# Transformer layer with two expert FFNs: one program, dense down products in three fp32r terms, routing later in the block

## The edit

The down products are split like the up products: `product` now writes x1*silu(x2) over the silu buffer, ScalarE rounds it to `h_hi` (`rounds`), GpSimd subtracts to get `h_lo` (`lo`), and TensorE makes three fp32r terms for each of six inner tiles and four groups of tokens, with the loop over inner tiles outermost. The low parts of most of `w1` and of `w2` and the conversion of `tri` move to GpSimd. `h` and the transposed input `xT` have one buffer each instead of two. The counts of a block (`ranks`, `cum_out`) are made in the block itself after its second tile, and the later half of the routing of the next block comes after the last `product`. The three stages become parts of one block, where the next stage waits on semaphores of the one before. Expert 1 loads after the last up product, experts 2 and 3 after the last down product. Re-indented lines are left out of the diff below.

```diff
 def up(b, f):
-    need(pe, h_ready, b.i * FC + f - 1)
+    need(pe, prod_ready, b.i * FC + f - 1)
...
-def downs(b, q):
-    need(pe, out_ready, 2 * b.i + q - 1)
-    for t in range(2 * q, 2 * q + 2):
-        for f in range(FC):
-            ...
-            last = pe.matmul(down[q][:, (t % 2) * C:(t % 2 + 1) * C],
-                             hT[b.odd][:, f, t * P:(t + 1) * P], w2[:, f, :],
-                             start=(f == 0), stop=(f == FC - 1))
+def downs(b, parts):
+    if 0 in parts:
+        need(pe, out_ready, 2 * b.i)
+    for f in parts:
+        pe.wait_ge(h_ready, b.i * FC + f + 1)
+        for t in range(TPB):
+            for h, w in ((h_hi, w2_hi), (h_hi, w2_lo), (h_lo, w2_hi)):
+                last = pe.matmul(down[t // 2][:, (t % 2) * C:(t % 2 + 1) * C],
+                                 h[:, f, t * P:(t + 1) * P], w[:, f, :], ...)
...
 # TensorE, block b
     turn_x(b.plus(1)); up(b, 0); logits(b.plus(1))
-    for f in range(1, FC):
-        up(b, f)
-    ranks(b.plus(1))
-    downs(b, 0)
-    downs(b, 1)
+    up(b, 1)
+    ranks(b)
+    up(b, 2); up(b, 3); up(b, 4); up(b, 5)
+    downs(b, range(FC))
...
 # ScalarE, block b
     out_xT(b.plus(1))
-    silus(b, 0); split_xT(b.plus(1)); silus(b, 1); exps(b.plus(1))
-    for f in range(2, FC):
-        silus(b, f)
-    std_of(b.plus(2))
+    silus(b, 0); rounds(b, 0); split_xT(b.plus(1))
+    silus(b, 1); rounds(b, 1)
+    for f in range(2, FC - 1):
+        silus(b, f); rounds(b, f)
+    silus(b, FC - 1); std_of(b.plus(2)); rounds(b, FC - 1); exps(b.plus(1))
+def rounds(b, f):
+    act.wait_ge(prod_ready, b.i * FC + f + 1)
+    act.activation(h_hi[:, f, :], silu[f % 2][:], ACT.Copy).then_inc(h_hi_ready, 1)
...
 # GpSimd
+def lo(b, f):
+    pool.wait_ge(h_hi_ready, b.i * FC + f + 1)
+    pool.tensor_tensor(h_lo[:, f, :], silu[f % 2][:], h_hi[:, f, :].bitcast(F32), ALU.subtract).then_inc(h_ready, 1)
...
 # VectorE
 def product(b, f):
-    need(dve, down_ready, 2 * (b.i - 1))
-    dve.tensor_tensor(hT[b.odd][:, f, :], up1[f % 2][:], silu[f % 2][:], ALU.mult).then_inc(h_ready, 1)
+    dve.tensor_tensor(silu[f % 2][:], up1[f % 2][:], silu[f % 2][:], ALU.mult).then_inc(prod_ready, 1)
...
+    # block b
+    product(b, 0); route_a(b.plus(1))
+    product(b, 1); lo_xT(b.plus(1))
+    product(b, 2); cum_out(b)
+    product(b, 3); ln_stats(b.plus(2))
+    product(b, 4); product(b, 5)
+    route_b(b.plus(1)); ln_apply(b.plus(2)); route_c(b.plus(1)); route_d(b.plus(1)); out_sum(b)
-    # before: route_a to route_c and lo_xT after products 0 to 3,
-    # then ln_stats, cum_out(b.plus(1)), ln_apply and out_sum after product 5
...
 # attention, TensorE
+pe.wait_ge(src_weighed, E)
...
 # attention, at its end
+def wait_free(eng):
+    wait_taken(eng, ("proj", BATCH - 1, 1))
+    eng.wait_ge(out_kept, 16 * (BATCH - 1))
...
 def program(nc, a):
-    added = ffn(nc, "d1", ...)            # each with `with nc.Block() as block:` of its own
-    attention(nc, "at", x1, x2, a, held, added)
-    ffn(nc, "d2", ...)
+    first, added, weighed = ffn(nc, "d1", ...)
+    second, wait_free, kept = attention(nc, "at", x1, x2, a, held, added, weighed)
+    third, _, _ = ffn(nc, "d2", ..., wait_free=wait_free, src_kept=kept)
+    with nc.Block() as block:
+        @block.tensor
+        def _(pe):
+            first.on_tensor(pe); second.on_tensor(pe); third.on_tensor(pe)
+        ...
```

More of the change, by code:

```diff
@@ L129, in token_major, with sync, gpsimd, tensor @@
     return dram[bass.ds(i * BLK, BLK), :].rearrange("(t p) n -> p t n", p=P)
+class Stage:
+    def sync(self, part):
+        self.on_sync = part
+    def gpsimd(self, part):
+        self.on_gpsimd = part
+    def tensor(self, part):
+        self.on_tensor = part
+    def scalar(self, part):
+        self.on_scalar = part
+    def vector(self, part):
+        self.on_vector = part
 @dataclass
@@ L140 @@
     xln: object
-    xT: object
+    w1: object
     xT_hi: object
@@ new lines, in _, with settle, gather_cum, gather_x @@
+        @block.gpsimd
+        def _(pool):
+            if wait_free:
+                wait_free(pool)
+            st = Steps(pool, held)
+            st.step(pool.memset(zrow[:], 0.0))
+            st.step(pool.memset(brow[:], 1.0e9))
+            st.step(pool.memset(e_unused[:], 0.0))
+            pool.wait_ge(w1_hi_ready, 2)
+            for k in range(1, FC):
+                pool.tensor_tensor(w1_piece(w1_lo[:], [k]), w1_piece(w1, [k]), w1_piece(w1_hi[:], [k]).bitcast(F32),
+                                   ALU.subtract).then_inc(pool_set, 1)
+            pool.wait_ge(const_in, 16 * N_CONST)
+            pool.tensor_copy(tri[:], tri_f[:]).then_inc(pool_set, 1)
+            pool.wait_ge(w1_hi_ready, 3)
+            pool.tensor_tensor(w2_lo[:], w2[:], w2_hi[:].bitcast(F32), ALU.subtract).then_inc(pool_set, 1)
+            def settle():
+                st.settle()
+                st.step(pool.tensor_tensor(e_unused[:, 0:1], e_unused[:, 1:2], e_unused[:, 2:3], ALU.add))
+            st.settle()
+            def gather_cum(g):
+                pool.wait_ge(cum_idx_ready, g + 1)
+                need(pool, token_ready, g)
+                settle()
+                for j in range(CH):
+                    pool.indirect_dma_start(cum_rows[:, j, :], None, cumtab,
+                                            bass.IndirectOffsetOnAxis(ap=cum_idx[:, j:j + 1], axis=0))\
+                        .then_inc(cum_in, 16)
+            def gather_x(g):
+                pool.wait_ge(x_idx_ready, g + 1)
+                need(pool, e_turned, 2 * g)
+                need(pool, wy_ready, g)
+                settle()
+                for j in range(CH):
+                    pool.indirect_dma_start(x_rows[:, j, :], None, xtab,
+                                            bass.IndirectOffsetOnAxis(ap=x_idx[:, j:j + 1], axis=0))\
+                        .then_inc(x_rows_in, 16)
+            def add_y(g, k):
+                pool.wait_ge(y_ready, g * GRP + k + 1)
+                if k == 0:
+                    pool.wait_ge(y_idx_ready, g + 1)
+                if g == 0 and k == 0:
+                    for b in range(2):
+                        pool.wait_ge(out_kept[b], 16 * (NBLK // 2))
+                need(pool, y_added, 32 * (g * GRP + k))
+                settle()
+                for idx, rows in ((y_idx[g % 2], y[g % 2]), (yt_idx[g % 2], yt[g % 2])):
+                    pool.indirect_dma_start(acc, bass.IndirectOffsetOnAxis(ap=idx[:, k:k + 1], axis=0),
+                                            rows[:, k, :], None, compute_op=ALU.add).then_inc(y_added, 16)
+            def lo(b, f):
+                pool.wait_ge(h_hi_ready, b.i * FC + f + 1)
+                pool.tensor_tensor(h_lo[:, f, :], silu[f % 2][:], h_hi[:, f, :].bitcast(F32), ALU.subtract)\
+                    .then_inc(h_ready, 1)
+            def dense_turn(b, more):
+                lo(b, 0)
+                if not more:
+                    pool.wait_ge(pad_kept, 16 * 4)
+                    for k in range(2):
+                        pool.wait_ge(tables_kept[k], 48 * (NBLK // 2))
+                    gather_cum(0)
+                lo(b, 1)
+                lo(b, 2)
+                lo(b, 3)
+                if not more:
+                    gather_x(0)
+                lo(b, 4)
+                lo(b, 5)
+            pairs_loop(nc, pool, NBLK, dense_turn)
+            gather_cum(1)
+            def group(g, more):
+                if more >= 1:
+                    gather_x(g + 1)
+                if more >= 2:
+                    gather_cum(g + 2)
+                for k in range(GRP):
+                    add_y(g, k)
+            every_group(group)
+            if not load_next:
+                pool.wait_ge(y_added, 32 * E)
@@ L768, in _ @@
-                out_rows(0)
-                out_rows_tail(0)
-                def group(g, more):
-                    expert_silus(g, 0, 0)
-                    expert_silus(g, 0, 1)
-                    for k in range(1, GRP):
-                        expert_silus(g, k, 0)
-                        out_yT(g, k - 1)
-                        expert_silus(g, k, 1)
-                    if more:
-                        out_rows(g + 1)
-                    out_yT(g, GRP - 1)
-                    if more:
-                        out_rows_tail(g + 1)
@@ new lines, in turn @@
+                        rounds(b, f)
+                    out_xT(b.plus(1))
+                    split_xT(b.plus(1))
+                    exps(b.plus(1))
+                    std_of(b.plus(2))
+                    return
+                if more:
+                    out_xT(b.plus(1))
+                silus(b, 0)
+                rounds(b, 0)
+                if more == 1:
+                    exps(b.plus(1))
+                if more == 2:
+                    split_xT(b.plus(1))
+                silus(b, 1)
@@ new lines, in turn, with out_rows @@
+                rounds(b, 1)
+                for f in range(2, FC - 1):
+                    silus(b, f)
```

(203 more changed lines are left out.)

1911 lines of the change are left out of this document (869 added, 1042 removed).

## The program it belongs to

```python
# x: (16, 512, 256) float32, 8192 tokens of 256 channels
x = x + 0.5 * ffn(layernorm(x))
x = x + attention(layernorm(x))      # 16 heads, latent size 32, rotary, causal
x = x + 0.5 * ffn(layernorm(x))      # the same weights again

def ffn(x):
    shared = swiglu(x, shared_w1, shared_w2)   # 256 -> 2*768 -> 256, for every token
    gates = softmax(x @ wg.T)                  # 64 experts
    w, idx = top_k(gates, 8);  w = w / w.sum(-1)
    # each expert takes up to 160 tokens in token order; their outputs, times w, are added
    return shared + experts(x, idx, w)
def swiglu(x, w1, w2):
    x1, x2 = split(x @ w1.T, 2)
    return (x1 * silu(x2)) @ w2.T
```

## Where the time went without the edit

| what | value |
|---|---|
| time, median of 3 | 3629.01 us (3626.33 to 3634.24) |
| the profiled execution: its own time, its span | 3628.38 us, 3626.7 us |
| TensorE busy in the whole span | 3405.1 us (94%) |
| VectorE, ScalarE, GpSimd busy | 1757.8, 1241.4, 1420.0 us |
| dense part of d1, 60 to 420 us (360 us): TensorE, VectorE, ScalarE, GpSimd busy | 358.86, 188.63, 136.18, 0.00 us |
| the same in d2, 2480 to 2840 us | 358.45, 186.86, 132.37, 0.00 us |
| granted clock there | 1.00 of full speed |
| TensorE idle at the start of d1, longest waits | 9.6, 6.0, 3.5 us |
| TensorE idle at the start of attention, longest wait | 9.2 us |
| TensorE idle at the start of d2, longest waits | 13.2, 5.5, 3.5 us |

### One profiled run, no edit

One profiled execution on the slowest core, in us unless ns is written; L12 is line 12 of the kernel. 1 busy time (PEld: TensorE's weight loads), 2 busy tenths in 40 slices (PEclk: granted clock), 3 DMA queues, 4 the chain that ended last, 5 costly groups with the idle time before them and its releaser, 6 DMA issues. The chain is left out here.

```text
span 3626.7 us, 58627 instructions
## 1 busy us (share of the span) xinstructions
PE 3405.1 (94%) x21064; PEld 2878.7 (79%) x21064; DVE 1757.8 (48%) x5881; ACT 1241.4 (34%) x2160; POOL 1420.0 (39%) x1459
## 2 busy tenths in 40 slices
PE   7999999999999779899899999979999999999998
PEld 6888879999999646666666666648888889999998
DVE  5555533232332257777777677745555432333332
ACT  3333311111111135555555565543333311111111
POOL 0000024555554456666666566510000045555553
PEclk9999999999999779999999999989999999999999
DMA  3222258888887256556655655632222377788884
GB/s 123 71 73 77 78 195 289 268 263 265 266 264 267 38 127 148 146 140 149 153 139 142 150 145 143 149 110 79 78 78 78 92 268 265 262 266 266 264 269 136
DMA packets 270752, 614.57 MB, mean 169 GB/s; under 512 B 55792, under 2 KB 178736, under 8 KB 253360
## 3 DMA queue, kind: packets, MB, share of 16 engines
q1 hardware_dynamic: 233136, 553.71, 48.3%
q0 software_dynamic: 37376, 57.71, 8.3%
HBM read 404.02 MB, written 71.99 MB: 131 GB/s over the span
## 5 line engine op out<-in xcount | busy, mean ns | idle before, releaser
L594 PE MATMUL d_up<-d_e_xT,d_held_w 128*128 128x160 f32 x6144 | 866.4, 299 | 1.5 <-ACT d_e_xT L750 1.3
L594 PEld LDWEIGHTS d_up<-d_e_xT,d_held_w 128*128 128x128 f32 x6144 | 842.6, 190 | 3.6 <-issue 2.4
L455 POOL TENSOR_TENSOR d_e_unused<-d_e_unused 128x1 f32<-128x1 f32 x192 | 51.2, 267 | 1532.1 <-DVE d_cum_idx L904 983.4
L1796 DVE CUSTOM_DVE_ANT_0 at_ring<-at_ring,at_mask 128x512 f32<-128x512 f32 (+3 forms) x1024 | 491.0, 510 | 265.2 <-PE at_ring L1477 263.5
L955 DVE TENSOR_TENSOR d_e_hT<-d_up,d_e_silu 128x480 f32<-128x480 f32 x256 | 168.2, 657 | 864.7 <-ACT d_e_silu L759 864.6
L604 PE MATMUL d_down<-d_e_hT,d_held_w 128*128 128x160 f32 x3072 | 440.6, 300 | 6.0 <-DVE d_e_hT L955 2.0
L604 PEld LDWEIGHTS d_down<-d_e_hT,d_held_w 128*128 128x128 f32 x3072 | 423.3, 190 | 12.8 <-issue 12.8
L1630 ACT ACTIVATE at_prob<-at_score 128x512 f32<-128x512 f32 (+1 forms) x704 | 373.2, 561 | 127.1 <-PE at_score L1524 122.9
L759 ACT ACTIVATE d_e_silu<-d_up 128x480 f32<-128x480 f32 x256 | 146.3, 571 | 761.4 <-PE d_up L594 761.4
L1477 PE MATMUL at_ring<-at_stacks 96*128 96x512 f32 (+3 forms) x1024 | 322.9, 370 | 87.2 <-DMA at_stacks<-at_parts 61.3
L1477 PEld LDWEIGHTS at_ring<-at_stacks 96*128 96x128 f32 x1024 | 191.2, 205 | 246.4 <-DMA at_stacks<-at_parts 71.9
(11 more groups left out here) (204 smaller groups left out, 5163.9 us busy)
## 6 DMA issues: line engine op xcount, KB each, us to landing
d_held_w<-in_experts SPq DMA_DIRECT2D x128, 2304.0 KB, 10.1
at_stacks<-at_parts SPq DMA_DIRECT2D x768, 128.0 KB, 2.4
xtab<-d_xln SPq DMA_DIRECT2D x32, 512.0 KB, 3.4
at_rot_ks<-at_lat_k SPq DMA_DIRECT2D x128, 128.0 KB, 2.1
at_rot_qs<-at_lat_q SPq DMA_DIRECT2D x128, 128.0 KB, 2.1
d_xin<-in_x SPq DMA_DIRECT2D x16, 512.0 KB, 5.4
d_xres<-in_x SPq DMA_DIRECT2D x16, 512.0 KB, 4.6
x<-d_xout SPq DMA_DIRECT2D x16, 512.0 KB, 3.1
```

The lines of the kernel that those rows point to most:

```text
L594: last = pe.matmul(dst[:, j * CAP:(j + 1) * CAP], e_w1[k][:, c, o:o + P], e_xT[:, c, k, :], start=(c == 0), stop=(c == CC - 1))
L1796: last = dve.tensor_tensor_reduce(w[:, j * width:(j + 1) * width], w[:, j * width:(j + 1) * width], mask[:, BLK - width:BLK], -1.0, 3.0e38 ...
```

## Timing with the edit

The edit saved 0.71% of the run time.

The kernel after takes 3597.5 us (3590.95 to 3612.36, 6 runs) against 3626.64 us before (3618.74 to 3634.24, 6 runs beside it): a ratio of 0.9929, 95% interval [0.9905, 0.9953], 29 us less by the medians. The forecast was 76 us less. The profiled execution after took 3597.96 us, with a span of 3596.2 us against 3626.7.

What follows compares the result with a forecast made beforehand. TensorE was taken to bound the kernel in the dense parts. From 3629 us, less 73 for the down products, plus 13 for waiting transposes, less 16 at borders and first blocks, came 3553 us, range 3520 to 3595.

Steps and rivals of the forecast that it cites:

- TensorE bounds the dense part, and a shorter row of matmuls shortens the end: Dense parts: TensorE, busy 358.86 of 360 us, is the bound; shortening its row of matmuls shortens the end, 32 times over.
- 72 terms at a step of 0.114 us, 8.2 us for the row, 73 us in all: Down products of a block: 72 fp32r matmuls take 8.2 us instead of 10.46, 2.3 us less, 73 over 32 blocks.
- Rounding and subtraction fit beside the up products: Dense blocks: ScalarE's rounding, some 0.6 us a tile, and GpSimd's subtraction, about 1.2, fit beside 2.7 us of up products.
- 0.4 us a block for transposes behind routing and layer norm, 13 us: End of each dense block: the next transpose may wait for VectorE's routing and layer norm; 0.4 us allowed, 13 us added.
- The strongest risk of the forecast: Dense blocks: VectorE's tail holds each transpose back 4 us, adding 54 us, to about 3667 us; chance of slower 0.05.
- 16 us less at borders and first blocks: Some 3 us at the border to d2, as much or more at attention's start, and shorter count waits: 16 us less.
- the wait of 6.0 us for the counts: First blocks of the dense parts: the 6 us waits for the counts shrink, within the 16 us less.
- the wait of 9.22 us for the barrier: Start of attention: without barriers some 3 us or more of this wait go, within the 16 us less.

## Afterwards

### Why the gain was 29 us and not 76

The main cause of the gain is the replacement of the float32 down products: with them put back alone the kernel took 3635.9 us, as long as the kernel before on the same chip (ratio 1.001 [1.000, 1.0019]), against 3597.5 us with the three terms, and the dense parts of the two `ffn` stages (d1 and d2) were 40.6 us longer. The largest loss that a run isolates is the order on VectorE, which does the layer norm of the next block but one behind the routing. With the layer norm moved ahead, and nothing else changed, the kernel took 3571.0 us, 26.5 us less; the dense parts gave 23 us, of which the forecast had allowed for 13. A steady block below is one of the 12 in the middle of a dense part.

Point by point:

- **TensorE bounds the dense part, and a shorter row of matmuls shortens the end: right.** With the layer norm ahead TensorE was busy 290.00 of 290 us in the steady blocks, and there the terms were worth 1.73 us a block against float32 products in the same order.
- **72 terms at a step of 0.114 us, 8.2 us for the row, 73 us in all: the mechanism right, the size off.** The step is 0.120 us and the row 8.64 us: 1.82 us less a block instead of 2.3, 58 us over 32 blocks. The step had been worked out as a difference of durations and a step rounded to 0.01 us, and 0.006 us a matmul is 14 us in sum. It could have been read from starts in the trace before: the fp32r matmuls of 256 columns in attention start 0.118 us apart (median).

```profile
1286.83 0.28 PE L1500 MATMUL at_ring<-at_wv_lo,at_xT_hi 128*128 128x256 f32 x1
1286.95 0.28 PE L1500 MATMUL at_ring<-at_wv_hi,at_xT_lo 128*128 128x256 f32 x1
```

- **Rounding and subtraction fit beside the up products: right for the steady blocks.** The rounding took 0.61 to 0.64 us and the subtraction 1.28 to 1.54 us a tile, and no down product of a steady block waited for them.
- **0.4 us a block for transposes behind routing and layer norm, 13 us: near in the steady blocks.** The order costs 0.53 us a block there, 12.6 us over 24. The strongest risk of the forecast, transposes held back by 4 us, did not come; with float32 products of 10.4 us the transposes did not wait at all.
- **All 32 blocks counted alike, and 16 us less at borders and first blocks: this step failed, and by most.** Some 3 us of the 16 were put on the border to d2 and as much or more on the one to attention, which was near (2.4 and 3.5 us). The rest was put on the first blocks, which grew instead, and a loss in the last blocks was put at nothing. The forecast came to -31 us for the four first blocks, the four last blocks and the borders together (8 blocks at 1.9 us, and 16). They measured +4: borders -3.5 and -2.4, first two blocks +1.9 and +0.6, last two +4.6 and +2.8. That is 35 of the 45 us by which the profiles fell short of the forecast; the steady blocks, -37 us instead of -45, are 8 more, and the other stages, +2.7 us together, the rest. That the steady blocks came so near is partly luck: the row gave 44 us there instead of 55 and the order cost 13 instead of 10, but the up products gave 6 us (17.00 us a block in d1 instead of 17.20, 16.84 in d2 instead of 17.11) that the forecast did not have.

What became of the edges: with the float32 products put back the first two blocks were still 3.7 us longer than before in each stage and the last two 7.0, so the new order and the moved work lengthened them. In the first two blocks the wait of 6.0 us for the counts went, as forecast, but the first block makes its own routing and then the next one's, and the layer norm stands behind that: TensorE waited 6.34 us for it. With the layer norm ahead the wait was 2.34 us, and these blocks were 6.6 us (d1) and 4.4 us (d2) shorter than after. With the layer norm ahead and float32 products together they took 78.7 and 78.6 us, less than the 80.8 and 81.4 before, so it was this order that made them longer. The forecast priced that order by a steady block and did not follow it through the first one. In the last two blocks GpSimd has the gathers between the low parts of the products; with the low parts taken out these blocks were 2.4 and 3.3 us shorter, and the time was the same within its spread (3603.0 us). What makes up the rest no run isolates; the trace of d1's last two blocks has TensorE waiting 4.9 us before and 11.2 us after, of which 2.5 us were for the routing of the last block and 4.2 us for a product that VectorE makes only after it has read gathered counts, and its granted clock at 0.50 for 13.7 us instead of 6.8. At the start of attention the wait of 9.22 us for the barrier went, but VectorE then stood 6.40 us for the load of d1's output, and TensorE's next wait, for VectorE, grew from 2.35 to 10.07 us, so that the border gave 3.5 us.

One suspicion fell: GpSimd's work on the low parts of the weights slows VectorE in the first block (below), but with that work on VectorE, in one run, the dense parts took 507.2 and 504.6 us instead of 507.8 and 503.2.

One stage more is not settled. The second expert part took 6.2 us more after than before in the profiles, and up to 27 us more in the other changed kernels, by waits for gathered rows: before, from 2920 to 3600 us,

```profile
PE d_side L572 <- DMA d_x_rows<-xtab,d_x_idx: 0.7, 1, 0.7
```

after, from 2905 to 3560 us,

```profile
PE d_side L644 <- DMA d_x_rows<-xtab,d_x_idx: 4.4, 1, 4.4
```

and in the profile of the kernel with float32 products put back (its slowest run of 11), from 2905 to 3655 us,

```profile
PE d_side L644 <- DMA d_x_rows<-xtab,d_x_idx: 21.4, 5, 8.6
```

With the layer norm ahead the profile shows no such wait. Whether the change brings them or an execution draws them by chance was not tried. For that reason the worth of the order and of the terms is given by the dense parts (23 and 41 us) beside the times (26.5 and 38 us), which contain it.

### What to carry to other kernels

When an engine that feeds the bottleneck has two jobs behind the same event, put first the one that the bottleneck's next instruction needs: that order alone was worth more than half as much here as the new matmuls. Shortening the bottleneck's row also shortens the cover for everything hidden behind it, so what it hid for nothing (all of VectorE's tail, under 10.4 us of down products) can begin to show (0.53 us a block, under 8.64 us). Price the first and last turns of a loop by their own waits and not as steady ones, and read a step between matmuls from starts, not from durations.

### What the runs showed of the hardware

- Three fp32r matmuls of 256 columns cost less than one float32 matmul of the same shape: 0.36 us against 0.436 us (48 records in 10.46 us, two to a matmul). The Trainium skill ("TensorE: Matmul & The Clock Gate", Back-to-back issue gap) gives an isolated gap of N/2.4 + 2.5 ns, an estimate of 109 ns for 256 columns; the steps here, at a granted clock of 1.00, with a weight load for each matmul, were 118 to 120 ns. For 512 columns the same section gives a sustained spacing of about 131 ns; the up products of this case start 0.23 us apart, and the measurement decides.
- Beside GpSimd's work on the weights, three VectorE operations of 128x4 elements took 1.20, 1.81 and 3.40 us, and each ended within 0.03 us of the GpSimd operation beside it: at 22.41, 24.25 and 27.69 us, where a subtraction of 128x512 elements, a conversion of 128x2048 and a subtraction of 128x1536 ended at 22.39, 24.22 and 27.67. With that work off GpSimd the same operations took 0.16 to 0.17 us. The Trainium skill ("GPSIMD Engine Reference", Specifications) says that the two engines share their SBUF interfaces and contend when VectorE's instruction has two SBUF inputs or runs in a 2-port mode. The trace agrees for the two operations with two tensor inputs (1.20 and 3.40 us); the third has a single tensor operand (1.81 us), and no row shows the mode in which it ran.
- After TensorE had stood idle for 4.5 us in the last block of d1, its matmuls ran at a granted clock of 0.50, the 1.2 GHz level, and the down products stepped by 0.21 us instead of 0.12; from 516.5 us the clock was at 1.00 again. Such a wait costs more than its length. The window (busy us of TensorE, weight loads, VectorE, ScalarE and GpSimd, then the clock):

```profile
512.50:516.00 3.50, 3.50 (x18) 3.50 (x17) 0.00 (x0) 1.16 (x3) 0.79 (x1) 0.50 0.18 37
```

- The indirect DMAs of a gather followed each other at 1.25 us on GpSimd's queue, but in one profile the first one of the program began 6 us after the instruction ahead of it (480.98 to 487.16 us, with the last block's low parts taken off GpSimd); in d2 the same gap was 0.56 us.
